# VectorE reads the chunks of position terms ahead of the near minima in attention with relative positions

## What was changed

In each step VectorE's read of the chunk that TensorE wrote at the end of the step before stood behind the near minima; it now stands ahead of the wait for the near scores, behind the far minimum. No instruction is added or taken away, and no other engine's program changes. The waits of the read go with it: for TensorE's chunk, for the stores of `qlin`, and, ahead of the first key terms of a group, for the four skewed loads of `band`.

```diff
                     if n % ST == 0 and 0 < n < STEPS:
                         prefetch(n // ST, ST - 1)
+                    if n % ST and n // ST + 1 < NG:
+                        prefetch(n // ST + 1, n % ST - 1)
                     if n < STEPS:
 
                         hd, t = divmod(n, NT)
...
                         dve.wait_ge(band_added, n + 1)
                         v.tensor_reduce(nmax[:, n % NM:n % NM + 1], found[:, 0:4 if at else 3], AX.X, ALU.min).then_inc(max_ready, 1)
-                    if n % ST and n // ST + 1 < NG:
-                        prefetch(n // ST + 1, n % ST - 1)
                     what, e, j = moe_slice(n - 4) or (None, 0, 0)
```

## The program it belongs to

```python
H, hd, S = 16, 16, 1024                       # heads, head size, tokens per core
rel = clip(r[:, None] - r[None, :], -64, 64) + 64
a_q, a_k, a_v = Eq[rel], Ek[rel], Ev[rel]
logits = (q @ k.T + q . a_k + k . a_q + a_q . a_k) / hd ** 0.5
attn = softmax(logits)
out = attn @ v + attn . a_v
# experts: 8, top 2, capacity 128: gelu(x @ wi[e]) @ wo[e], weighted by the router
return x + out + ffn
```

## Where the time went without the edit

| | |
|---|---|
| time, median of 3 runs | 551.76 us (549.52 to 555.64) |
| the profiled execution | 557.23 us; span of its slowest core 555.3 us |
| span of the cores | 545.8 to 555.3 us |
| mean granted clock | 0.895 to 0.906 |
| TensorE (PE) busy | 445.8 us, 80% |
| VectorE (DVE) busy | 351.8 us, 63% |
| ScalarE (ACT) busy | 291.7 us, 53% |
| GpSimd (POOL) busy | 281.9 us, 51% |
| chain that ended last | PE 43%, DMA 16%, DVE 15%, issue 8%, SyncE's queue 8% |
| of it, by line | PE po L660 9%, SyncE L361 5%, PE pk L574 4%, PE pk L559 2% |

### Profiler output for the unedited kernel

The page is one execution under the profiler, slowest core; times in us unless marked ns, Lnnn a source line. Parts: engine busy times, 40 slices in busy tenths (PEclk is TensorE's granted clock), DMA queues, the critical chain, the costliest instruction groups (busy, mean ns, idle before and its releaser), DMA issues.

```text
span 555.3 us, 16057 instructions; the slowest of 8 cores (545.8 to 555.3 us)
## 1 busy us (share of the span) xinstructions
PE 445.8 (80%) x5846; PEld 358.5 (65%) x5846; DVE 351.8 (63%) x1060; ACT 291.7 (53%) x705; POOL 281.9 (51%) x427
## 2 busy tenths in 40 slices
PE   0789846686889988679989997689899989888566
PEld 0458632364668776568888876577788877666454
DVE  3679665866756767437766666548466675767344
ACT  0122533554745756427755765437465776776433
POOL 9131058976535564345643654345353845588400
PEclk9976957567999999779999999879899999989868
DMA  7138945457862554685863647568735544556962
GB/s 215 68 102 305 191 110 200 172 194 211 256 174 77 136 170 129 191 261 154 250 183 91 163 137 216 175 192 229 231 113 142 134 124 139 163 147 95 77 80 77
DMA packets 82116, 89.91 MB, mean 162 GB/s; under 512 B 7672, under 2 KB 63477, under 8 KB 82040
## 3 DMA queue, kind: packets, MB, share of 16 engines
q1 hardware_dynamic: 80504, 85.74, 53.3%
q0 software_dynamic: 1536, 3.15, 5.4%
HBM read 53.93 MB, written 35.98 MB: 162 GB/s over the span
## 4 chain that ended last, share of the span: by engine, by line
PE 43%; DMA 16%; DVE 15%; issue 8%; SPq 8%; POOL 4%; ACT 4%; DVEq 1%; ACTq 0%; POOLq 0%
PE po L660 9%; SPq L361 5%; PE aux L705 5%; PE lg L604 5%; PE aux L697 5%; PE pk L574 4%; PE tpy L635 4%; DMA band<-eout,row_from 3%; PE tpx L620 3%; DMA prow<-prob 3%; DVE least L1331 2%; DVE lg L1335 2%; DMA band<-skew 2%; PE pk L559 2%; DMA xt<-in_x 2%
## 5 line engine op out<-in xcount | busy, mean ns | idle before, releaser
L1300 DVE TENSOR_REDUCE least<-lg 128x1 f32<-128x512 f32 x128 | 87.9, 687 | 43.8 <-PE lg L604 43.5
L941 ACT ACTIVATE probT<-tpx 128x512 f32<-128x512 f32 x128 | 77.3, 604 | 71.3 <-PE tpx L620 68.1
L1012 POOL TENSOR_TENSOR near_band<-band,consts 128x256 f32<-128x256 f32 x128 | 92.4, 737 | 28.9 <-DVE least L1335 23.2
L1331 DVE TENSOR_REDUCE least<-lg 128x1 f32<-128x256 f32 (+1 forms) x128 | 54.9, 429 | 77.0 <-PE lg L604 76.0
L953 ACT ACTIVATE prob<-lg,nmax 128x256 f32<-128x256 f32 x128 | 60.5, 473 | 45.0 <-DVE nmax L1339 37.1
L660 PE MATMUL po<-probT,vb 128*18 128x128 f32 x2048 | 73.2, 286 | 4.3 <-issue 4.1
L604 PE MATMUL lg<-ka,qa 96*128 96x128 bf16 (+5 forms) x288 | 70.4, 273 | 2.2 <-DVE qlin L1090 1.4
L604 PE MATMUL lg<-kb,qb 96*128 96x384 bf16 (+2 forms) x224 | 64.9, 307 | 8.0 <-DMA kb<-opnd_b 8.0
L635 PE MATMUL tpy<-consts,prob 128*128 128x128 f32 x256 | 54.8, 297 | 13.2 <-ACT probT L958 12.3
L660 PEld LDWEIGHTS po<-probT,vb 128*18 128x18 f32 x2048 | 53.1, 102 | 15.6 <-issue 11.3
L1038 POOL TENSOR_SCALAR mfull<-nmax 128x4 f32<-128x4 f32 x32 | 8.0, 248 | 91.1 <-DVE nmax L1339 91.0
(11 more groups left out here) (192 smaller groups left out, 936.8 us busy)
## 6 DMA issues: line engine op xcount, KB each, us to landing
prow<-prob SPq DMA_DIRECT2D x96, 128.0 KB, 4.6
band<-skew SPq DMA_DIRECT2D x16, 576.0 KB, 5.6
near<-prow SPq DMA_DIRECT2D x64, 128.0 KB, 4.3
wi<-in_wi SPq DMA_DIRECT2D x16, 512.0 KB, 6.0
xn<-in_wo SPq DMA_DIRECT2D x16, 512.0 KB, 6.5
skew<-qlin SPq DMA_DIRECT2D x14, 512.0 KB, 5.5
prow<-prob SPq DMA_DIRECT2D x32, 96.0 KB, 2.1
qb<-opnd_b SPq DMA_DIRECT2D x16, 96.0 KB
```

Source lines behind the costliest of these rows:

```text
L941: a.activation(places(NT // 2, NT), tpx[:], ACT.Exp, scale=-1.0).then_inc(tpx_read, 1)
L1012: p.tensor_tensor(near_band[:, n % NW], band[:, hd % NB, t * P:t * P + WIN], inside[:], ALU.mult).then_inc(unfolded, 1)
L1300: v.tensor_reduce(found[:, 0:1], bank(far_bank(n)), AX.X, ALU.min).then_inc(far_least, 1)
L1331: v.tensor_reduce(found[:, 1:2], yb[:, end:], AX.X, ALU.min)
```

## Timing with the edit

The kernel now needs 0.59% less time.

The changed kernel takes 549.49 us (median of 19 runs, 546.63 to 555.15) against 553.0 us of the kernel before in the same measurement (19 runs, 549.17 to 558.25). The ratio is 0.9941 with a 95% interval of 0.9919 to 0.9962, so it gains 0.59%, or 0.0059 x 553.0 = 3.3 us.

The account below looks back on a forecast made before the run. It took the loop of TensorE's chunk writes and VectorE's reads behind the near minima to bound many steps, with DMA and SyncE's load issue limiting the gain: 551.8 - 3 - 6 + 2 + 2 = 546.8 us, range 540.5 to 553.

Parts of the forecast that it names:

- Most of TensorE's waits for the chunk reads should vanish: TensorE's 30 waits for VectorE's reads of pk, 21.3 us, mean 0.71: the change takes 1.08 us out of their loop.
- A third of the 9.7 us of waits in the first stretch: 92 to 150 us, chain largely through DMA and VectorE's other work: a third of 9.7 us of waits gained, 3 us.
- the other 11.6 us of waits: TensorE's chunk-read waits outside the first stretch: a bit over half gained, 6 us, as SyncE's load issue holds group heads.
- The later near part: The chunk read pushes nmax and ScalarE's exponentials by some 0.3 us in about 70 steps, mostly into slack: 2 us lost.
- The wait of a group's first key read for the skewed loads: Near minima now stand behind a group's first read, which waits for the skewed load: 2 us lost over three groups.
- The rival: ScalarE's work behind nmax paces the steps: 0.3 us in 72 steps loses 22 us, about 556 us; slower by over 1%: 0.07.

## Afterwards

### Why the prediction was right in its direction and too high in its gain

The prediction of 546.8 us meant a gain of 5.0 us (0.9%) on 551.8; measured were 3.3 us (0.59%, interval 0.38 to 0.81%). The time of 549.49 us lies inside the range of 540.5 to 553.

Three terms of the kernel are needed here. In each group of 32 steps, TensorE writes "chunks" of position terms to one bank, `pk`. VectorE reads the 16 chunks of a group that hold query terms in steps 2 to 17 (query reads) and the 8 with key terms in steps 21 to 28 (key reads). `nmax` is the value that VectorE reduces for each query behind the near minima; ScalarE's exponential needs it.

The main cause of the gain is that the reads of key terms left the loop that paced their steps. TensorE can write the next chunk only when VectorE has read the last, and ahead of that read stood 1.08 us of work on the near scores. Between the exponentials of steps 81 and 93, VectorE held 11% of the chain that ended last before the change and less than 1% after it. These steps shrank by 2.2 us at an equal granted clock of 1.000: 45.5 us on 14 cores of the four kernels with the key reads behind the near minima, 43.2 us on 17 cores of the four kernels with all or most of them ahead. With the key reads moved but for the first of each group, and no query read, the kernel ran at 0.9915 (0.9881 to 0.9949) of the time before. With all key reads moved and no query read it ran at 0.9972 (0.9940 to 1.0004), which is not clear of the noise, while TensorE's waits for them fell from 6.5 to 2.1 us. With the query reads alone moved it ran at 1.0026 (0.9997 to 1.0055), although twice as much waiting vanished, 10.2 us.

Point by point:

- Most of TensorE's waits for the chunk reads should vanish: right. Together they fell from 20.5 to 6.0 us (mean of the cores).
- A third of the 9.7 us of waits in the first stretch, 92 to 150 us, is kept as a gain of 3 us: wrong, and the largest miss. Steps 1 to 17 took 58.3 us before and 59.1 after, and 58.1 with the query reads alone ahead. From 80 to 145 us, TensorE's waits sum to the same 19.2 us before and after (without the one for the first operand load); they only changed their names. Transfers and SyncE's queue held 52% of the chain of the kernel before in these steps; the prediction saw that and still credited a third.
- Over half of the other 11.6 us of waits is kept as a gain of 6 us: too much. The later query waits brought nothing that stands out (again 1.0026 with the query reads alone). Of the 4.6 us by which the key waits fell, the steps 49 to 61 and 81 to 93 give back 0.7 + 2.7 = 3.4 us.
- The later near part costs 2 us, as nmax comes later: the waits came, and larger. TensorE's wait for ScalarE's copies of the transposed probabilities rose from 12.4 to 19.8 us, but in the first group it was slack: with the query reads ahead and ScalarE copying before it takes the exponential, that wait was gone there and steps 1 to 17 stayed at 58.1 us. The same wasn't tried in the later groups, so this 2 us stays unmeasured.
- The wait of a group's first key read for the skewed loads, now ahead of the near minima, costs 2 us: the wait came as said, and the size is compatible. VectorE idled 4.94 us for the load ahead of the near minima, and the exponential behind them 5.49 us. The two kernels that leave only this read at the end ran 0.57% below their partners, about 3 us, with intervals that overlap. Steps 17 to 29 show 1.7 and 0.9 us of it, in part clock, steps 49 to 61 1.1 and 0.3 us, and steps 81 to 93 nothing at equal clock. Between 1 and 3 us is what these runs allow.
- The rival, in which ScalarE's work behind nmax is the pace of all 72 steps (556 us), didn't come true: the ratio is below 1. In the first group the wait for the copies could be removed without effect.

The sum is nearer to the measured time than its terms are. It credited 3 + 6 = 9 us for waits, and 3.4 us of gain can be placed in stretches, with any cost inside these already taken off. The 4 us charged beside the 9 brought the sum back to 1.7 us from the measured gain, and that is in part luck.

What is left open: that SyncE's queue and its transfers pace the first group is read from the chain and from waits that move but don't shrink. No run relieved SyncE itself, and no run took away the waits for GpSimd's parts and for the exponentials, which also hang on nmax.

### What to carry to other kernels

Count waits taken away only in the stretches where the engine that waits sets the pace. With the query reads alone moved, 10.2 us of TensorE's waits vanished, 9.5 us of others took their place and nothing was gained; the key reads had only 4.4 us of waits to give, and what gain could be placed stands in their steps. Look at the granted clock of a stretch before comparing its length: in steps 81 to 93 it made up about a third of the 3.4 us between two of these kernels. When a block is moved up in an in-order engine, its own waits move with it: leave the one instance at the old place that waits for a transfer. The Trainium skill has the same advice for a DMA ("DMA: Bandwidth & Descriptors", section "Rules for kernel authors"): issue it early and wait on its semaphore late; the two pairs of kernels that differ in this one read lean the same way, with 0.57% each, though the intervals of each pair overlap.

### What was not expected of the hardware

Nothing of the chip itself. What surprised was how closely slack is kept: in 65 us of the first group, eight kernels with different orders on VectorE and ScalarE had 18.7 to 20.1 us of TensorE waits (without the one for the first operand load), whatever they waited for.
